# Routed experts in a one-core GNN and mixture-of-experts layer: tiles of 128 slots, rows gathered by GpSimd, two tiles in flight

## The chip, the cores and the metric

The kernel runs on 1 core of one Trainium2 chip. The metric is the device time of one execution in microseconds; three runs of the kernel before are given, and one further execution was taken with the hardware profiler. The engines are TensorE (PE; its weight loads are listed as PEld), VectorE (DVE), ScalarE (ACT), GpSimd (POOL) and SyncE (SP), which only issues DMAs. An L with a number is a line of the kernel before.

## The reference

One layer on 3125 nodes with 256 features: a graph convolution over 50000 edges, then a mixture of experts. All in float32. Cut to what the change touches:

```python
x = x + gnn(layernorm(x), ...)          # 50000 edges, not touched by the change but for side work
xn = layernorm(x)
shared = gelu(xn @ W1s + b1s) @ W2s + b2s           # 256 -> 1024 -> 256
rw = softmax(xn @ Wr)                               # 8 experts
topw, topi = top_k(rw, 2); topw = topw / sum(topw)
mask = sum(one_hot(topi, 8) * topw)
h = gelu(einsum('bsd,edf->bsef', xn, W1p) + b1p)    # each expert: 256 -> 1024 -> 256
priv = einsum('bsef,efd->bsed', h, W2p) + b2p
x = x + shared + einsum('bsed,bse->bsd', priv, mask)
```

Only two experts of a token have a gate that is not zero, so the kernel computes those two alone. It pads the nodes to 3200 (25 node tiles of 128).

## The kernel before

There are five blocks, one after the other, each with a program for every engine: nodes, edges, update, shared expert, routed experts. Every product of the experts is made from three matmuls of the one-pass type float32r, since each operand is split into a high and a low part (`whi`/`wlo` of the weights, `xhi`/`xlo` of the columns, `hhi`/`hlo` of the hidden values): high x high, high x low, low x high.

**Slots.** In the shared block, VectorE works out the router and gives each (token, expert) pair a slot: an expert's slots are whole tiles of TOK = 256, at least LEAST = 3 tiles. `slots_d` in DRAM holds a whole row for each slot: 256 features, token number, gate (ROW = 258 words). It is filled with blank rows during the edge loop (SP, L517, one fill of 256 rows in each of 49 turns, behind the loads of the edge inputs `e_st` and `sh_st`). In the shared block SP loads the feature rows of each node tile twice (L1337), GpSimd copies position and gate next to them (L1404, L1406) and scatters them to `slots_d` by an indirect DMA (L1414), 50 of them in all.

**The routed block, tile by tile.** For each tile of 256 slots:
- SP loads the rows (L1679) into one buffer, as soon as VectorE has taken token numbers and gates from it (`meta_done`).
- TensorE transposes them, four times 128x128 (`turn`, L1837, in the middle of the tile before); ScalarE copies the result (L1735), VectorE splits it into `xhi` and `xlo` (L1768, L1770).
- TensorE computes the hidden values in 8 parts f of 128: 6 matmuls each, the weights' 128x128 piece stationary, 256 slots moving (`up_product`, L1259). ScalarE applies gelu (L1729), VectorE splits into `hhi` and `hlo` (L1777, L1781).
- Only after all 8 parts, TensorE computes the output: for every f and both halves m of the tile 3 matmuls, 128 slots stationary, 256 features of W2 moving (`down_product`, L1266).
- VectorE copies the token numbers, adds the bias and multiplies by the gate (L1799, L1800, L1803) into `ob[m]`; GpSimd adds the rows to `out` by an indirect DMA that accumulates (L1705), one after the other: it waits for each to land before it frees `ob[m]` (`ob_free`).

VectorE waits for that `ob_free` at the end of a tile, ahead of the next tile's work in its queue.

**Weights.** An expert's W1 and W2 (2 MB) go to `raw` in two DMAs, issued together (L1225, L1227), and are split in 8 pieces of 512 columns, ScalarE making `whi` (L1751) and VectorE `wlo` (L1818), four pieces in each of the first two tiles of the expert before. `whi` and `wlo` have two buffers each. `raw` takes the next expert's weights when all 8 pieces are split.

The experts run in a loop of pairs, the last two written out; an expert's first two tiles are written out, the others are a loop with its length from `counts_i`.

## Time and profile before

| what | us |
|---|---|
| median of 3 runs (lowest to highest) | 1528.34 (1524.47 to 1534.82) |
| the profiled execution | 1526.82 |
| its span, first to last instruction | 1524.9 |
| nodes, 0 to 60: TensorE busy | 32.8 |
| edges, 60 to 836: TensorE busy | 605.8 |
| update, 836 to 928: TensorE busy | 72.4 |
| shared expert, 928 to 1110: TensorE busy | 154.7 |
| routed experts, 1110 to 1509: TensorE busy | 367.4 |
| last adds, 1509 to 1525: TensorE busy | 0.4 |

Mean granted clock of TensorE over the span is 0.866 of its 2.4 GHz; it is granted at full (1.00) or half (0.50). The profile lists, for a stretch, an engine, a line or a tile, how long instructions took, how long the engine was idle before them and what ended the wait. Matmuls are pipelined, so the duration of one (0.28 us) is longer than the distance from one start to the next.

### The profile page before, as it was taken

The page shows a single profiled execution, that of the slowest core. Times are in us where ns is not written, and L with a number is a line of the kernel's source. Part 1 is how long each engine was busy: PE and PEld are TensorE (multiplying, and loading weights), DVE is VectorE, ACT ScalarE, POOL GpSimd, SP SyncE. Part 2 cuts the span into 40 slices and gives each one's busy share as a digit, 9 for nine tenths or more (in the row PEclk, how much of TensorE's full clock was granted, in tenths as well). Part 3 has the DMA queues.
Part 4 walks back from the last instruction along what each step waited for, and adds up shares of the span by engine and source line. Part 5 has one row for each costly group of instructions (what it writes and reads, how often), then busy time and mean ns, then how long its engine had stood idle before and what let it go on. Part 6 is the DMA issues. An engine that isn't in the chain of part 4 may idle for free. (4 is left out here: it accounts for less than half of the span.)

```text
span 1524.9 us, 30800 instructions
## 1 busy us (share of the span) xinstructions
PE 1233.6 (81%) x8929; PEld 1038.7 (68%) x8930; DVE 782.4 (51%) x1903; ACT 721.6 (47%) x2362; POOL 577.3 (38%) x595
## 2 busy tenths in 40 slices
PE   4628887888877778787888788888889889798995
PEld 3416665566655555565667567878889889798995
DVE  6504444444444444443456576433356656666764
ACT  4605555555555555554558356333343344343432
POOL 3354444445444545454540000553213224232332
PEclk9758778778788988888779897999999999899998
DMA  4332333233333323233323447454242433234222
GB/s 147 104 93 83 90 85 93 83 93 89 90 83 85 97 82 96 83 93 86 93 74 92 161 173 242 155 178 154 73 144 47 98 83 72 63 86 97 39 46 35
DMA packets 118076, 150.92 MB, mean 99 GB/s; under 512 B 29502, under 2 KB 97246, under 8 KB 117888
## 3 DMA queue, kind: packets, MB, share of 16 engines
q1 hardware_dynamic: 84528, 81.22, 17.3%
q0 software_dynamic: 29568, 65.62, 17.2%
q10 hardware_dynamic: 3920, 3.41, 0.7%
q8 instruction: 22, 0.36, 0.1%
q14 instruction: 38, 0.31, 0.1%
HBM read 104.55 MB, written 45.63 MB: 98 GB/s over the span
## 5 line engine op out<-in xcount | busy, mean ns | idle before, releaser
L706 PE MATMUL psY<-prod,hots 128*64 128x128 f32 x2352 | 374.8, 320 | 63.6 <-issue 62.8
L706 PEld LDWEIGHTS psY<-prod,hots 128*64 128x64 f32 x2352 | 325.5, 164 | 93.3 <-issue 93.3
L563 ACT ACTIVATE hots<-hot,sh_st 128x64 f32<-128x64 f32 x1568 | 384.8, 334 | 0.2 <-issue 0.2
L702 PE MATMUL psY<-prod,hots 128*64 128x256 f32 x784 | 286.8, 480 | 37.1 <-issue 30.2
L538 POOL DMA_INDIRECT x_wlo<-h_tab,src_sb x224 | 216.0, 964 | 209.3 <-DVE prod L610 138.7
L621 DVE SCALAR_TENSOR_TENSOR y_sb<-psY,mask,y_sb 128x256 f32 x196 | 85.7, 479 | 372.0 <-remote 338.4
L1705 POOL DMA_INDIRECT out_rows<-q_ob,q_index x58 | 123.3, 2126 | 316.4 <-DVE q_ob L1803 214.2
L538 POOL DMA_INDIRECT rows<-h_tab,src_sb x168 | 161.0, 959 | 160.7 <-DVE prod L610 112.7
L552 ACT ACTIVATE hid<-psE 128x256 f32<-128x256 f32 x98 | 37.2, 380 | 358.3 <-remote 289.4
L690 PE MATMUL psW<-fc_w,hid 64*128 64x256 f32 x784 | 146.7, 448 | 47.7 <-issue 47.5
L1266 PE MATMUL q_psB<-x_whi,q_hhi 128*128 128x256 f32 x464 | 141.1, 304 | 27.6 <-DVE q_hlo L1781 27.6
L1729 ACT ACTIVATE q_hf<-q_psA,q_b 128x256 f32<-128x256 f32 x232 | 109.7, 473 | 110.0 <-PE q_psA L1259 107.2
L702 PEld LDWEIGHTS psY<-prod,hots 128*64 128x64 f32 x784 | 97.5, 158 | 90.5 <-issue 82.0
L690 PEld LDWEIGHTS psW<-fc_w,hid 64*128 64x128 f32 x784 | 82.7, 207 | 97.0 <-issue 86.3
L1266 PE MATMUL q_psB<-x_whi,q_hlo 128*128 128x256 f32 x464 | 136.9, 295 | 0.0
L1266 PE MATMUL q_psB<-x_wlo,q_hhi 128*128 128x256 f32 x464 | 136.8, 295 | 0.0
L1259 PE MATMUL q_psA<-q_xhi,x_whi 128*128 128x256 f32 x464 | 132.3, 285 | 3.4 <-DVE q_xlo L1770 2.1
L1259 PE MATMUL q_psA<-q_xlo,x_whi 128*128 128x256 f32 x464 | 131.1, 282 | 0.0
L1259 PE MATMUL q_psA<-q_xhi,x_wlo 128*128 128x256 f32 x464 | 130.9, 282 | 0.0
L1266 PEld LDWEIGHTS q_psB<-x_whi,q_hhi 128*128 128x128 f32 x464 | 93.7, 202 | 30.3 <-issue 29.8
L681 PE MATMUL psE<-e_st,w 16*128 16x256 f32 x196 | 77.0, 474 | 27.7 <-DMA e_st<-in_ele_t 23.4
L1781 DVE TENSOR_TENSOR q_hlo<-q_hf,q_hhi 128x256 fp32r<-128x256 f32 x232 | 94.1, 416 | 0.0
(209 smaller groups left out, 2266.9 us busy)
## 6 DMA issues: line engine op xcount, KB each, us to landing
x_raw<-in_w SPq DMA_DIRECT2D x18, 1024.0 KB, 8.2
slots_d<-blank SPq DMA_DIRECT2D x49, 258.0 KB
x_slot_tile<-slots_d SPq DMA_DIRECT2D x30, 258.0 KB, 2.7
s_row<-xn_d SPq DMA_DIRECT2D x50, 128.0 KB
x_wlo<-h_tab,src_sb POOLq DMA_INDIRECT x224
x_sb<-in_x SPq DMA_DIRECT2D x5, 640.0 KB, 5.8
h_tab<-x_sb ACTq DMA_DIRECT2D x5, 640.0 KB, 3.3
u_x<-in_x SPq DMA_DIRECT2D x5, 640.0 KB, 7.2
```

What stands on the lines that cost most here:

```text
L538: pool.indirect_dma_start(out=rows[t % RING][:, c, :, :].rearrange("p a u -> p (a u)"), out_offset=None, in_=h_tab, in_offset=bass.Indirec ...
L563: ins = nc.scalar.activation(hots[p][:, c, n, :], hot[p][:, c, :], ACT.Copy, scale=sh_st[p][:, 4 * c + n:4 * c + n + 1])
L621: ins = nc.vector.scalar_tensor_tensor(out=acc, in0=psY[p][:, 0:FEAT], scalar=mask[:, half, at(j)], in1=acc, op0=ALU.mult, op1=ALU.add)
L681: nc.tensor.matmul(psE[p][:, 0:PART], w0[:], e_st[p][:], start=True, stop=True).then_inc(hid_done, 1)
L690: ins = nc.tensor.matmul(psW[p][:, c, :, :], hid[p][part, P * (c % 2):P * (c % 2) + P], fc_w[part, :, :], start=True, stop=True)
L702: nc.tensor.matmul(psY[p][0:SPAN, 0:FEAT], hots[p][:, c, 0, :], prod[p][:, c, 0:4, :].rearrange("p a u -> p (a u)"), start=(c == 0), stop= ...
L706: ins = nc.tensor.matmul(side[:, k::3 - k, :][:, 0:2, :], hots[p][:, c, k + 1, :], prod[p][:, c, 4::k + 1, :][:, 0:2, :], start=(c == 0 an ...
L1259: ins = nc.tensor.matmul(ps, w1_part(w, k, f), x(k), start=(n == 0), stop=(n == len(terms) - 1))
L1266: ins = nc.tensor.matmul(ps, h, w2_part(w, f), start=(f == 0 and n == 0), stop=(f == FC - 1 and n == 2))
L1705: pool.indirect_dma_start(out=out, out_offset=bass.IndirectOffsetOnAxis(ap=index[m][:], axis=0), in_=ob[m][:], in_offset=None, compute_op= ...
L1729: nc.scalar.activation(hf[f][:], psA[f % 4][:, 0:TOK], ACT.Gelu, bias=b1_st[:, f:f + 1]).then_inc(gelu_done, 1)
L1781: nc.vector.tensor_tensor(hlo[:, f, :], hf[f][:], hhi[:, f, :].bitcast(F32), ALU.subtract).then_inc(hlo_done, 1)
```

## The change

The diff does five things.

1. TOK becomes 128 (SUB = 1). A tile has one half; up matmuls move 128 columns, and a tile has two transposes. An expert has at least three tiles of 128.
2. `slots_d` holds two words for each slot, token and gate, place (slot mod 128) x PLACES + slot / 128, so that one DMA brings the whole table into SBUF (`meta_all`). It is filled in one DMA ahead of the edge loop. In the shared block SP's loads of rows and GpSimd's copies go; the 50 scatters carry 8 bytes for each slot. VectorE works out the places with some integer steps more.
3. GpSimd gathers a tile's rows from `xn_d` with an indirect DMA (`gather_rows`), into one buffer, after the transposes that read the buffer last (`turned`); in its loop the gather of tile d + 4 stands between the add of tile d and the wait for that add to land.
4. TensorE is staggered: in every step f of a tile it computes the down matmuls of the tile before and the up matmuls of this one. `xhi`, `xlo` and `psB` have two sides, chosen by a register (`side`). VectorE computes the output of a tile two tiles later, after its first steps. The columns are copied straight into `xhi` by ScalarE, and `xlo` is taken from PSUM.
5. W1 and W2 are loaded and split apart: W2 of an expert in that expert's own first tile, W1 of the next expert in the second, four pieces each, in the steps f = 4 to 7. All eight experts are written out.

```diff
-TOK = 256
+TOK = P
...
+    slots_d = dram("slots_d", (SLOTS, 2), I32)
 
     with ExitStack() as whole:
...
             sp.wait_ge(blank_set, 1)
-            sp.dma_start(out[NPAD:NPAD + P, :], blank[:, 0:FEAT]).then_inc(z_out, 16)
+            for dst in (out, v["xn_d"]):
...
+            load_w1(sp, raw, v["w1"], 0, w_in)
+            load_w2(sp, raw, v["w2"], 0, w_in)
+            sp.wait_ge(z_out, 16 * 3)
...
+            for t in range(NT):
+                g = t // GROUP
+                if t % GROUP == 0 and g > 1:
+                    pool.wait_ge(sent[g % 2], 32 * GROUP * (g // 2))
+                pool.sem_inc(send_go, 1)
+                for k in range(2):
+                    pool.indirect_dma_start(
+                        out=slots_d, out_offset=bass.IndirectOffsetOnAxis(ap=pos_i[:, t, k:k + 1], axis=0),
+                        in_=meta_i[:, t, k, :], in_offset=None).then_inc(sent[g % 2], 16)
+
+            pool.wait_ge(sent[0], 32 * GROUP * ((NG + 1) // 2))
+            pool.wait_ge(sent[1], 32 * GROUP * (NG // 2))
+            pool.dma_start(meta_all[:].rearrange("p n m c -> p (n m) c"), slots_d.rearrange("(p n) c -> p n c", p=P)
+                           ).then_inc(meta_in, 16)
+            pool.wait_ge(meta_in, 16)
+            gather_rows(nc, pool, v, 0)
...
+def gather_rows(nc, pool, v, s):
+
+    index, rows, meta_all = v["slot_index"], v["slot_rows"], v["meta_all"]
+    for m in range(SUB):
+        ins = pool.tensor_copy(index[:, m:m + 1], meta_all[:, at(s), m, 0:1].rearrange("p o c -> p (o c)"))
+    ins.then_inc(v["index_set"], 1)
+    pool.wait_ge(v["index_set"], s + 1)
+    pool.sem_inc(v["gather_go"], 1)
+    for m in range(SUB):
+        pool.indirect_dma_start(
+            out=rows[:, m, :], out_offset=None, in_=v["xn_d"],
+            in_offset=bass.IndirectOffsetOnAxis(ap=index[:, m:m + 1], axis=0)).then_inc(v["rows_in"], 16)
...
+            for e in range(3, EXPERTS + 1):
+                sp.wait_ge(w1_lo, (e - 2) * HALF_W)
+                load_w1(sp, raw, w1, e, w1_in)
+                sp.wait_ge(w2_lo, (e - 2) * HALF_W)
+                load_w2(sp, raw, w2, e, w2_in)
...
         def _(pool):
...
+            def add(d, m):
+
+                pool.wait_ge(ob_done, d * SUB + m + 1 + 2 * SUB)
+                pool.sem_inc(add_go, 1)
+                pool.indirect_dma_start(
+                    out=out, out_offset=bass.IndirectOffsetOnAxis(ap=index[m][:], axis=0),
+                    in_=ob[m][:], in_offset=None, compute_op=ALU.add).then_inc(added, 16)
+
+            def landed(d, m):
+
+                pool.wait_ge(added, (d * SUB + m + 1) * 16)
+                pool.sem_inc(ob_free, 1)
+
+            def rows_of(s):
+
+                pool.wait_ge(turned, s)
+                gather_rows(nc, pool, v, s)
+
+            all_but_two = pool.value_load(counts_i[0:1, 2 * EXPERTS:2 * EXPERTS + 1], min_val=LEAST * EXPERTS - 2,
+                                          max_val=TILES - 2)
...
+            for s in range(1, 4):
...
-                tile(first)
-                tile(second(first))
-                further(pool, n, first, tile)
-
-            experts(pool, expert)
+                    add(d, m)
+                    if m == 0:
+                        rows_of(within(d + 4, TILES + 1))
+                    landed(d, m)
+            for d in range(2):
...
+            def columns(s):
+
+                side = act.snap(s % 2)
+                act.wait_ge(turned, s + 1)
+
+                act.wait_ge(xlo_done, s + 1)
+                nc.scalar.activation(xhi[:, at(side), :, :].rearrange("p o k n -> p (o k n)"), psX[:, 0:KC * TOK], ACT.Copy
+                                     ).then_inc(xhi_done, 1)
...
+                    if f == 1:
+                        columns(s + 1)
+                    if after is not None and f >= FC - HALF_W:
+                        after(f - (FC - HALF_W))
...
+                tile(first, e, split_w2 if e > 0 else None)
+                tile(within(first + 1), e, split_w1 if e + 1 < EXPERTS else None)
...
+            def output(s, e):
+
+                side = dve.snap(s % 2)
+                done = within(s - 2)
+                dve.wait_ge(ob_free, s * SUB + SUB)
+                dve.wait_ge(down_done, s + 1)
+                for m in range(SUB):
+                    nc.vector.tensor_copy(index[m][:], meta_all[:, at(done), m, 0:1].rearrange("p o c -> p (o c)"))
+                    nc.vector.tensor_tensor(biased[:, m, :], psB[:, at(side), m, :].rearrange("p o f -> p (o f)"),
+                                            b2_sb[:, e + 1, :], ALU.add).then_inc(biased_done, 1)
+                for m in range(SUB):
+                    dve.wait_ge(biased_done, s * SUB + m + 1)
+                    nc.vector.tensor_scalar(ob[m][:], biased[:, m, :],
+                                            meta_all[:, at(done), m, 1:2].rearrange("p o c -> p (o c)").bitcast(F32),
+                                            None, ALU.mult).then_inc(ob_done, 1)
...
+            def tile(s, e, done=None, after=None):
...
+                    if f == 0 and done is not None:
+                        output(*done)
+                    if f == 2:
+                        split_x(s + 1)
+                    if after is not None and f >= FC - HALF_W:
+                        after(f - (FC - HALF_W))
...
+                tile(first, e, (first, e - 1) if e > 0 else None, split_w2 if e > 0 else None)
+                tile(within(first + 1), e, (within(first + 1), e - 1) if e > 0 else None,
+                     split_w1 if e + 1 < EXPERTS else None)
...
+            def down(s, e, f, side):
+                h = e % 2
+                pe.wait_ge(hlo_done, s * FC + f + 1 + FC)
+                if f == 0:
+
+                    pe.wait_ge(ob_done, s * SUB + SUB)
+                for m in range(SUB):
+                    for k, (a, w) in enumerate(((hhi, whi[1 - h]), (hhi, wlo[1 - h]), (hlo, whi[1 - h]))):
+                        ins = nc.tensor.matmul(psB[:, at(side), m, :].rearrange("p o f -> p (o f)"),
+                                               a[:, f, P * m:P * m + P], w2_part(w, f),
+                                               start=(f == 0 and m == 0 and k == 0), stop=(f == FC - 1 and k == 2),
+                                               skip_group_check=True)
+                if f == FC - 1:
+                    ins.then_inc(down_done, 1)
...
+            def tile(s, e, done=None):
+
+                h = e % 2
+                side = pe.snap(s % 2)
+                if done is not None:
+                    done_side = pe.snap(done[0] % 2)
+                for f in range(FC):
+                    if done is not None:
+                        down(*done, f, done_side)
+                    if f == 0:
+                        pe.wait_ge(xlo_done, s + 2)
+                    pe.wait_ge(gelu_done, s * FC + f + 1)
+                    up_product(nc, psA[f % 4][:, 0:TOK], whi[1 - h], wlo[1 - h],
+                               lambda k: xhi[:, at(side), k, :].rearrange("p o n -> p (o n)"),
+                               lambda k: xlo[:, at(side), k, :].rearrange("p o n -> p (o n)"), f).then_inc(up_done, 1)
+                    if f == 1:
+                        turn(s + 1)
...
+            for e in range(EXPERTS):
+                n, first = extent(pe, e)
+                if e > 0:
+                    pe.wait_ge(w1_lo, e * HALF_W)
+                    pe.sem_inc(begun, 1)
+                tile(first, e, (within(first - 1), e - 1) if e > 0 else None)
+                if e > 0:
+                    pe.wait_ge(w2_lo, e * HALF_W)
+                    pe.sem_inc(begun, 1)
+                tile(within(first + 1), e, (first, e))
+                further(pe, n, first, lambda s, e=e: tile(s, e, (within(s - 1), e)))
+            last = within(first + n - 1)
+            side = pe.snap(last % 2)
+            for f in range(FC):
+                down(last, EXPERTS - 1, f, side)
```

## Rows read from the trace of the kernel before

**Rows 1.** Busy time by stage: shared stage, routed stage (then clock, DMA share, GB/s).
```profile
928.00:1110.00 182.00, 154.70 (x1084) 152.19 (x1084) 78.75 (x194) 76.25 (x169) 62.47 (x127) 0.91 0.48 154
1110.00:1509.00 399.00, 367.44 (x2902) 361.64 (x2903) 252.29 (x785) 154.38 (x326) 120.20 (x56) 0.94 0.33 77
```

**Rows 2.** Chain that ended last: start us, us, what.
```profile
1133.82 9.32 DMA out_rows<-q_ob,q_index
...
1418.59 8.65 DMA out_rows<-q_ob,q_index
...
1485.79 5.63 PE q_psA L1259 x48
...
1494.30 0.44 PE q_psX L1837 x4
1494.74 2.88 PE q_psB L1266 x24
1497.61 5.63 PE q_psA L1259 x48
```

**Rows 3.** Timeline of TensorE: start us, us, what; up matmuls of 320 and 256 columns.
```profile
1000.05 0.31 PE L1259 MATMUL s_psA<-cols_lo,x_whi 128*128 128x320 f32 x1
...
1005.92 0.31 PE L1259 MATMUL s_psA<-cols_hi,x_wlo 128*128 128x320 f32 x1
...
1254.90 0.28 PE L1259 MATMUL q_psA<-q_xhi,x_wlo 128*128 128x256 f32 x1
...
1257.38 0.28 PE L1259 MATMUL q_psA<-q_xhi,x_wlo 128*128 128x256 f32 x1
```

**Rows 4.** Instructions of one line: duration ns min/median/max, first and last start.
```profile
L1259 PEld LDWEIGHTS q_psA<-q_xhi,x_whi x464: 186/188/330, 1113.3 to 1502.6; 128*128 128x128 f32 x155
L1053 PEld LDWEIGHTS u_psX<-u_xT,u_wr x100: 85/90/138, 860.9 to 926.2; 128*8 128x8 f32 x100
L1837 PEld LDWEIGHTS q_psX<-ident,x_slot_tile x120: 138/141/231, 1110.3 to 1506.2; 128*128 128x128 f32 x120
```

**Rows 5.** The adds (page, line, timeline) and a gather with its landing (timeline).
```profile
L1705 POOL DMA_INDIRECT out_rows<-q_ob,q_index x58 | 123.3, 2126 | 316.4 <-DVE q_ob L1803 214.2
L1705 POOL DMA_INDIRECT out_rows<-q_ob,q_index x58: 1549/1550/5987, 1128.5 to 1515.9; - x58
1515.92 1.55 POOL L1705 DMA_INDIRECT out_rows<-q_ob,q_index  x1 [3.56 <-DMA out_rows<-q_ob,q_index]
64.26 0.96 POOL L538 DMA_INDIRECT x_wlo<-h_tab,src_sb  x1 [0.30 <-issue]
67.53 0.96 DVE L606 TENSOR_TENSOR prod<-psW,x_wlo 128x768 f32<-128x768 f32 x1 [3.67 <-DMA x_wlo<-h_tab,src_sb]
```

**Rows 6.** Instructions of one line: duration ns min/median/max, first and last start.
```profile
L1777 DVE CAST q_hhi<-q_hf x232: 274/286/611, 1116.4 to 1503.8; 128x256 fp32r<-128x256 f32 x116
L1781 DVE TENSOR_TENSOR q_hlo<-q_hf,q_hhi x232: 405/417/468, 1117.0 to 1504.3; 128x256 fp32r<-128x256 f32 x116
L1818 DVE TENSOR_TENSOR x_wlo<-x_raw,x_whi x56: 679/685/691, 1118.5 to 1435.4; 128x512 fp32r<-128x512 f32 x56
L1751 ACT ACTIVATE x_whi<-x_raw x56: 619/624/631, 1116.8 to 1430.2; 128x512 fp32r<-128x512 f32 x56
L1729 ACT ACTIVATE q_hf<-q_psA,q_b x232: 458/474/478, 1115.0 to 1503.3; 128x256 f32<-128x256 f32 x116
```

**Rows 7.** A pause (timeline), and two stretches at half clock (columns as rows 1).
```profile
1259.48 0.38 PE L1266 MATMUL q_psB<-x_whi,q_hhi 128*128 128x256 f32 x1 [1.82 <-DVE q_hlo L1781]
1110.30:1117.10 6.80, 4.85 (x22) 4.45 (x23) 2.12 (x7) 2.05 (x5) 0.00 (x0) 0.50 0.99 336
1260.60:1263.60 3.00, 3.00 (x16) 3.00 (x16) 2.31 (x9) 0.00 (x0) 0.29 (x1) 0.50 0.24 36
```

**Rows 8.** The edge inputs' tile e_st: who waited for it (us, times).
```profile
  PE psE L681: 23.4, 14
```

**Rows 9.** Register operations ahead of VectorE's L621: duration ns min/median/max.
```profile
L621 DVEq FUSED_REGOPS  x196: 57/75/123, 110.9 to 835.1; - x196
```

More of the change, by code:

```diff
@@ L46 @@
 WW = KC * HID + FC * FEAT
[L47 removed]
+assert NG * GROUP == NT and T % 2 == 0
 C_S = float(np.float32(np.sin(np.pi / 8.0)))
@@ L1293, in shared_block @@
         ob = sb("s_ob", [P, GROUP, FEAT])
-        row = [[sb(f"s_row{j}{k}", [P, ROW]) for k in range(2)] for j in range(GROUP)]
-        pos_st = [sb(f"s_pos{j}", [P, 2], I32) for j in range(GROUP)]
         TALL = [P, NT, EXPERTS]
@@ L1328, in _ @@
         def _(sp):
-            def load_rows(turn, group):
-                first = [sp.snap((group * GROUP + j) * P) if turn is not None else (group * GROUP + j) * P
-                         for j in range(GROUP)]
-                for j in range(GROUP):
-                    if turn is not None:
-                        sp.wait_ge(row_free, turn * GROUP + j + 1)
-                    for k in range(2):
-                        sp.dma_start(row[j][k][:, 0:FEAT], xn_d[at(first[j], P), :]).then_inc(row_in[j], 16)
             def load_xnew(tile):
@@ L1632, in routed_block @@
         block = ctx.enter_context(nc.Block())
-        def experts(eng, expert):
-            def one(e, h):
-                n = eng.value_load(counts_i[0:1, at(e)], min_val=LEAST, max_val=TILES)
-                first = eng.value_load(counts_i[0:1, at(e + EXPERTS)], min_val=0, max_val=TILES - LEAST)
-                expert(e, h, n, first)
-            with eng.Fori(0, EXPERTS // 2 - 1) as pair:
-                one(pair * 2, 0)
-                one(pair * 2 + 1, 1)
-            one(EXPERTS - 2, 0)
-            one(EXPERTS - 1, 1)
+        HALF_W = PIECES // 2
@@ L1650, in further, with within, extent @@
+        def within(value, most=TILES - 1):
+            return nc.s_assert_within(value, 0, most, skip_runtime_bounds_check_because=
+                                      "the experts' tiles add up to TILES at most")
+        def extent(eng, e):
+            n = eng.value_load(counts_i[0:1, e:e + 1], min_val=LEAST, max_val=TILES)
+            first = eng.value_load(counts_i[0:1, EXPERTS + e:EXPERTS + e + 1], min_val=LEAST * e, max_val=TILES - LEAST)
+            return n, first
         def further(eng, n, first, tile):
@@ L1652, in further @@
             with eng.Fori(2, n) as i:
-                tile(nc.s_assert_within(first + i, 0, TILES - 1, skip_runtime_bounds_check_because=
-                                        "the experts' tiles add up to TILES at most"))
-        def second(first):
-            return nc.s_assert_within(first + 1, 0, TILES - 1, skip_runtime_bounds_check_because=
-                                      "every expert has its first two tiles")
-        def splits_next(e):
-            return not (isinstance(e, int) and e == EXPERTS - 1)
@@ L1755, in expert @@
                 act.sem_inc(begun, 1)
-                further(act, n, first, tile)
-            experts(act, expert)
+                further(act, n, first, lambda s, e=e: tile(s, e))
         @block.vector
@@ L1823, in expert @@
                 dve.sem_inc(begun, 1)
-                further(dve, n, first, tile)
-            experts(dve, expert)
+                further(dve, n, first, lambda s, e=e: tile(s, e, (s, e)))
+            output(first + n, EXPERTS - 1)
+            output(first + n + 1, EXPERTS - 1)
         @block.tensor
         def _(pe):
-            pe.sem_inc(down_done, SUB)
             def turn(s):
-                pe.wait_ge(rows_in, (s + 1) * 16)
+                pe.wait_ge(rows_in, (s + 1) * SUB * 16)
+                pe.wait_ge(xlo_done, s + 1)
```

284 lines of the change are left out of this document (101 added, 183 removed).

## The prediction

> **What bounds the kernel now.** I read first the busy time by stage [rows 1]. The diff touches the routed experts (1110 to 1509 us), and in passing the edge stage (60 to 836) and the shared expert (928 to 1110). In the routed stage TensorE is busy 367 of 399 us at a mean granted clock of 0.94; VectorE, the next, 252.
>
> Next the chain that ended last [rows 2]. A tile of the last expert shows the pace without disturbance: 5.63 us for 48 up matmuls, 2 x 2.88 for 48 down matmuls, 0.44 for four transposes, 11.82 us from one first matmul to the next (1485.79 to 1497.61). 29 tiles (464 loads of a kind, 16 a tile [rows 4]) at 11.82 make 343 us. The other 56 are disturbance: the chain has landings of the output add of 8 to 10 us, ten between 1133.8 and 1427, the first and the last shown, and after each TensorE waits for VectorE and then runs for some us at half clock (0.50) [rows 7]. So at most some 56 us are to be won from a better pipeline, and only while the work on TensorE doesn't grow.
>
> **What TensorE's work becomes.** Tiles: the router's choices, worked out from the reference's inputs, are 835, 813, 745, 750, 751, 774, 774 and 808 tokens; the 75 padded nodes go to experts 0 and 1. In 256s and at least three that is 4, 4, 3, 3, 3, 4, 4, 4 = 29, as the trace has. In 128s it is 8, 7, 6, 6, 6, 7, 7, 7 = 54: 6912 slots instead of 7424, 7% less.
>
> Down matmuls keep their form (128 slots stationary, 256 columns moving): 24 a tile. Up matmuls don't: the 128x128 piece of weights is stationary and the slots move. There are still 48 a tile, so 54 x 48 = 2592 for 29 x 48 = 1392, each with its own weight load, and only 128 columns move. All turns on the price of such a pair. The trace has none: this number type moves 256 or 320 columns everywhere.
> - Now: 21 intervals of 256-column pairs take 2.48 us, 118 ns each; 40 intervals of 320-column pairs take 5.87 us, 147 ns [rows 3]. At 2.4 GHz 256 and 320 columns are 107 and 133 ns, so each has some 12 ns on top.
> - Lower end: if only columns count, the slope of 29 ns for 64 columns gives 118 - 58 = 60 to 62 ns.
> - The load: its duration at the slowest minus the fastest is what doubling the cycle adds, so cycles / 2.4. Weights of this type, 128 columns: 330 - 186 = 144 ns, 346 cycles; 8 columns of f32: 138 - 85 = 53 ns, 127 cycles; for transposes, 128 columns: 231 - 138, 223 cycles [rows 4]. The first two give 219 cycles for 120 columns, 1.8 a column, so 234 cycles or 97 ns of pure loading for 128 columns (an estimate from these rows), while a transpose's loads need half. At 256 columns such a load hides behind the matmul before; at 128 (53 ns of columns) it can't.
> - Upper end of that case: no gain at all, 118. I take 97 and the same 12 on top: 110 ns. Far end: four times the column rate, as when the type loses its single pass, 213 ns.
>
> And the addresses: buffers now change sides with a register (side = s % 2), in the moving operand of every up matmul and the target of every down matmul; no matmul of the trace has a register in its address. On VectorE each such operand is a register operation of 57 to 123 ns, median 75, ahead of the instruction [rows 9]. TensorE's sequencer can run them ahead of the pair that works, so I cost them at nothing under 110 ns a pair; if issuing doesn't overlap, a pair takes 75 plus its own issue (bounds 0 and 75 more, 72 pairs a tile; I stay at 0, since a register operation is shorter than a pair).
>
> So a tile is 48 x 0.110 + 24 x 0.118 + 2 x 0.11 = 8.33 us, 54 of them 450 us where 343 stood. The work of the bound engine grows by 107 us, which is more than all the disturbance there is.
>
> Here the Trainium skill speaks otherwise: "TensorE: Matmul & The Clock Gate", section "Back-to-back issue gap", gives 81 ns for a sustained load and matmul of 128 columns and 131 ns for 512. This trace's 320 columns already take 147 ns, so it doesn't agree with the second figure; of the first it shows nothing. By 81 ns TensorE's part of a tile would be an estimated 6.94 us, not 8.33, and the gain or loss would be decided by the loop that comes next.
>
> **What else is on the path of a tile.** The gather. Rows have one buffer, and on GpSimd the gather of tile d+4 stands behind the add of tile d, which waits for VectorE's output(d) in tile d+2, after its second up group; TensorE needs those rows one tile later, after its second up group. The loop: gelu 0.6 (0.24 wait as now, 0.36 for half the columns of 0.47), two VectorE steps 0.21 + 0.28 (from 0.29 and 0.42 at 256), output 0.92 (0.15, 0.42 and 0.35 as now), add issue 1.55, index copy and gaps 0.8, gather from issue to landing 3.27 (64.26 to 67.53 in the edge stage [rows 5]): 7.6 us. It is below 8.33 by 0.7, so hidden, but no faster TensorE could go under it. The two VectorE terms and the gelu are scaled from 256- and 512-element rows [rows 6]. GpSimd's issue, though, is stretched in some tiles: up to 5.99 us instead of 1.55, and the mean of the 58 is 2.13, so 33 us of excess in all [rows 5], mostly in tiles that split weights. Splits stay 56 in number, four in each of an expert's first two tiles.
>
> Stalls I put on the path: before the second tile of experts 1 to 7 TensorE waits for the last split of W2, which comes after the last up group: 0.24 + 0.36 + 0.62 (ScalarE's piece) + 0.69 (VectorE's) + 0.1 = 2.0 us, 7 times, 14; late gathers: the 33 us over 14 splitting tiles are 2.4 each, less the 0.7 of cover 1.7, in the 7 tiles that split W1, 12 (in the 7 others those 2.0 us cover it). Together 26, bounds 0 and 60. Behind GpSimd's wait for an add stand only the next gather and add. A pause of 1.82 us was followed by 3 us at 0.50 [rows 7], 1.5 lost; if some 5 of these 14 pauses do that it is 8 (bounds 0 and 24). VectorE and ScalarE have 5.2 and 3.5 us of work in a tile, 8 and 6 in one that splits: under 8.33.
>
> **Earlier stages.** Out go the fills of slots_d beside the edge loop, the loads of rows (two for each of 25 node tiles) and three small GpSimd copies a node tile in the shared stage; the 50 scatters stay, with 8 bytes a slot for 1032. TensorE waited 23.4 us for edge inputs behind those fills, 14 times [rows 8]: the gain there lies between 0 and 23; for the shared stage, whose row loads stand ahead of a group's store on SP's queue, 0 to 9, a third of the 27 us in which TensorE is not busy there (182 less 155 [rows 1]). I take -8 for both: arithmetic sets the pace. The new integer steps of the slot table (about eight small VectorE operations, some 2 us) run once, and the gather of tile 0 is done long before 1110: cost nothing; without that cover, 2 us.
>
> **The sum.** 1110.3 (first transpose) + 1.6 (its columns copied and split; 3.0 now, to 1113.3 [rows 4]) + 449.8 + 3.4 (half clock in the first 6.8 us, as now [rows 7]) + 26 + 8 + 14.1 (from TensorE's end to the end: the last two adds still come one after the other, 1.1 + 0.9 + 5.1 + 0.9 + 9.0 behind the last up group, less the 2.8 of the last down matmuls; 5.1 is an add's period and 9.0 its issue to the end of the span [rows 5]; 15.5 now) - 8 = 1605. With 1.9 us around the span (1526.8 against 1524.9) 1607; the median of the runs is 1.5 above the profiled one: **1609 us**, 5.3% slower.
>
> **Rivals.**
> - *Loads don't bind, and the gather loop is short.* Pairs at 62 ns make a tile 6.03 on TensorE; with a loop of 6.2 the stage is 335 us, the total 1494, faster. For it: background loads might run two deep. Against: the cycles of a load [rows 4], and the loop of 7.6. It decides below a tile of 6.5 us.
> - *Loads don't bind, the gather loop does.* 54 x 7.6 = 410: 1569; at a loop of 6.5 to 7.1 within 1% of now. The wait moves to TensorE's transposes, on a gather's landing. By the 81 ns that the Trainium skill's page (above, the same section) gives, it is this case too.
> - *TensorE's sequencer binds*: 75 ns of register operation and up to as much again for issuing load and matmul, for all 72 pairs. At 140 ns a pair a tile is 10.3 us, 54 are 556: 1715. It decides from 110 ns a pair on. For it: the 75 ns [rows 9]; against: nothing else of TensorE's work waits on those registers.
> - *The type is slow under 256 columns* (213 ns, tile 13.3): 718 us, and the 34 of stalls and clock are covered: 1843. For it: the kernel before never goes below 256 columns. Against: a load is the only thing in the rows that gets relatively dearer.
> - *Not ahead at all*: GpSimd's issue stretched in every tile (loop 7.6 + 4.4 = 12.0): 648 us, which holds the 26 of stalls: 1781. For it: one row buffer; against: the median issue is an undisturbed 1.55.
>
> **Chances.** Forecast 0.58; first rival 0.09 (faster); second 0.12, of which 0.06 ends within 1% and 0.06 slower; third (sequencer) 0.10; fourth (slow type) 0.07; fifth 0.04. Faster by over 1% 0.09, same 0.06, slower 0.85; 1% is about what a measurement of this kernel can tell (its three runs spread over 0.7%). Within the forecast, pairs of 97 to 118 ns (-34, +21), stalls and clock (-34, +50) and the earlier stages (-24, +8) would at their extremes reach 1517 and 1688. The range takes in the second and third rival too, 1515 to 1745, and leaves out the first, fourth and fifth, 0.20.
>
> **What would show it.** Right: up pairs spaced 105 to 118 ns at full clock while 128 columns move, TensorE busy over 90% of a routed stage of 470 to 500 us, some 8.4 us a tile in an expert's later tiles, waits at the transposes below 1 us outside the splits. Wrong: pairs near 62 ns and TensorE idle before its transposes (then the second rival, or the first if the loop is short); pairs of 130 ns or more with register operations between them (third); near 213 (fourth); a period of 10 or more with GpSimd's issue at 4 to 6 us (fifth); or an edge stage shorter by over 20 us.

## The result, and the profile after

The changed kernel is slower: a ratio of 1.112 to the kernel before (95% interval 1.106 to 1.119). Its median is 1747.98 us (1698.67 to 1757.85, ten runs), that of the kernel before, run beside it, 1529.74. In eight of the ten runs the granted clock was lower than in the profiled execution (0.81 to 0.83 for 0.84), at 1733 to 1758 us; the ratio leaves these out and rests on the two others, the median takes them in, and what they lost beyond the profiled execution left no trace. The profiled execution took 1701.23 us with a span of 1699.4; it is what the prediction's sum, 1607, is to be held against: 94 us more.

Busy time by stage, shared and routed (columns as in [rows 1]: TensorE, its loads, VectorE, ScalarE, GpSimd, then granted clock, DMA share, GB/s):

```profile
928.00:1138.00 210.00, 161.66 (x1108) 154.51 (x1106) 81.06 (x204) 80.29 (x180) 52.22 (x55) 0.83 0.24 77
1138.00:1682.00 544.00, 516.19 (x3990) 513.26 (x3991) 283.37 (x1133) 208.92 (x543) 151.95 (x162) 0.88 0.24 55
```

TensorE is busy 95% of the routed stage, but its mean clock went from 0.94 to 0.88; the shared stage is longer, with more idle time (210 less 162, where it was 182 less 155) and a lower clock (0.83 for 0.91). Neither is what the change was priced by. What it was priced by is in the timeline of TensorE, at full clock: three up matmuls that move 128 columns, and between them the transposes of three tiles in a row (start, us, what).

```profile
1386.02 0.44 PE L1833 MATMUL q_psX<-ident,x_slot_rows 128*128 128x128 f32 x2
...
1394.47 0.42 PE L1833 MATMUL q_psX<-ident,x_slot_rows 128*128 128x128 f32 x2
...
1400.27 0.28 PE L1277 MATMUL q_psA<-q_xlo,x_whi 128*128 x1
1400.38 0.28 PE L1277 MATMUL q_psA<-q_xhi,x_wlo 128*128 x1
1400.50 0.27 PE L1277 MATMUL q_psA<-q_xhi,x_whi 128*128 x1
...
1402.89 0.41 PE L1833 MATMUL q_psX<-ident,x_slot_rows 128*128 128x128 f32 x2
```

110 to 120 ns from one up matmul to the next, and 8.45 and 8.42 us from tile to tile: the forecast's 110 ns and "some 8.4 us a tile". The loads of weights last what they did in [rows 4] (186/192/337).

The waits of TensorE in the routed stage, and GpSimd's for VectorE's output (us in total, times, longest):

```profile
POOL out_rows L1669 <- DVE q_ob L1781: 327.5, 53, 12.6
PE q_psB L1846 <- DVE x_wlo L1806: 19.4, 7, 2.8
```

Seven times TensorE waits for the last split of W2, 2.75 to 2.85 us each; otherwise it waits only at the stage's start. GpSimd waits for VectorE, not the other way round. Now the clock. The chain around the first of the seven pauses (start, us, what):

```profile
1224.29 0.63 PE q_psA L1277 x6
...
1228.62 0.61 DVE x_wlo L1806
1229.23 0.47 issue
1229.70 0.63 PE q_psB L1846 x3
1230.33 1.21 PE q_psA L1277 x6
...
1233.46 0.45 PE q_psX L1833 x2
...
1249.16 0.45 PE q_psX L1833 x2
```

After the pause six up matmuls take 1.21 us for 0.63, and a tile 15.70 (1233.46 to 1249.16). The clock by stretches shows how long (columns as above):

```profile
1141.10:1161.60 20.50, 15.61 (x73) 15.43 (x74) 4.56 (x21) 4.12 (x12) 2.31 (x4) 0.51 0.33 105
1161.60:1229.90 68.30, 65.49 (x572) 65.08 (x572) 40.41 (x163) 29.95 (x78) 20.96 (x23) 1.00 0.22 45
1229.90:1250.30 20.40, 20.40 (x99) 20.40 (x99) 7.95 (x29) 6.52 (x16) 2.80 (x3) 0.51 0.32 85
...
1301.50:1322.00 20.50, 20.50 (x100) 20.50 (x100) 8.01 (x29) 6.52 (x16) 2.81 (x3) 0.51 0.31 86
...
1363.00:1369.80 6.80, 5.25 (x25) 5.26 (x26) 2.01 (x8) 1.12 (x3) 0.00 (x0) 0.52 0.52 167
...
1550.70:1584.80 34.10, 34.10 (x165) 34.10 (x164) 12.73 (x49) 9.83 (x25) 5.70 (x6) 0.50 0.18 45
...
1629.20:1632.60 3.40, 3.40 (x20) 3.40 (x20) 1.46 (x6) 1.09 (x3) 0.00 (x0) 0.55 0.02 5
```

One stretch at half clock at the stage's start and one behind each of the seven pauses (one of 6.8 and one of 20.5 us are between the rows shown): 133 us at half clock, in which TensorE is 100% busy most of the time. In the routed stage of the kernel before there are nine such stretches, of 3.4 to 6.8 us each (two of them in [rows 7]), although its pauses, of 1.8 to 5.0 us, are no shorter on the whole; the longest, of 4.97 us, ends inside one of 6.8 us (timeline and stretch of the kernel before):

```profile
1201.76 0.58 PE L1266 MATMUL q_psB<-x_whi,q_hhi 128*128 128x256 f32 x1 [4.97 <-DVE q_hlo L1781]
...
1199.10:1205.90 6.80, 4.14 (x19) 4.14 (x20) 5.79 (x21) 0.00 (x0) 2.24 (x2) 0.50 0.28 58
```

The other part, the shared stage, is seen by holding three engines' timelines side by side (start, us, what, idle time before it and what ended it): GpSimd, scattering to the slot table, then TensorE, then VectorE.

```profile
973.03 0.98 POOL L1401 DMA_INDIRECT slots_d<-meta_i,pos_i  x1 [0.30 <-issue]
...
1035.65 0.97 POOL L1401 DMA_INDIRECT slots_d<-meta_i,pos_i  x1 [0.31 <-issue]
...
1004.27 0.37 PE L1284 MATMUL s_psB<-x_whi,s_hhi 128*128 128x256 f32 x1 [1.52 <-issue]
1006.37 0.37 PE L1284 MATMUL s_psB<-x_wlo,s_hhi 128*128 128x256 f32 x1 [1.72 <-issue]
1007.77 0.58 PE L1284 MATMUL s_psB<-x_whi,s_hlo 128*128 128x256 f32 x1 [1.03 <-issue]
1028.33 0.58 PE L1284 MATMUL s_psB<-x_whi,s_hhi 128*128 128x256 f32 x1 [19.97 <-DVE s_ob L1480]
...
1027.38 0.42 DVE L1477 TENSOR_TENSOR s_biased<-s_psB,x_b 128x256 f32<-128x256 f32 x1 [38.80 <-remote]
```

From 971.5 to 1036.6 GpSimd issues all 50 scatters in one row, one each 1.27 us. Some 12 us into the row TensorE slows down: but for bursts of a few matmuls it starts one each 0.7 to 3 us, inside one product and waiting for nothing that the profile shows ("issue"). VectorE does nothing for 38.8 us, although the 24 matmuls whose result it takes ended at 989.6; TensorE then waits 20 us for VectorE. Some us after the row ends, both run at their pace again. VectorE's program also waits at that place for a load and a store that SP issued at 968.1 and 967.7, and the profile doesn't say which wait ended last; but the DMA engines moved next to nothing meanwhile (stretch, columns as above: DMA share 0.02), so their bandwidth was not what was short.

```profile
996.00:1028.00 32.00, 3.82 (x9) 2.44 (x9) 0.58 (x2) 0.00 (x0) 24.38 (x26) 0.50 0.02 1
```

In the kernel before, copies and waits for landings and for row loads break the scatters up into tens (GpSimd, the last two tens):

```profile
1040.87 0.96 POOL L1414 DMA_INDIRECT slots_d<-s_row,s_pos  x1 [0.30 <-DMA slots_d<-s_row,s_pos]
...
1065.37 0.97 POOL L1414 DMA_INDIRECT slots_d<-s_row,s_pos  x1 [18.86 <-DMA s_row<-xn_d]
```

### The profile page after: what moved, and what is told of

The parts are those of the page before. It is cut to its first block and busy times, and to the rows that moved or that the text cites. A ratio compares the mean times of both kernels' runs of the same rounds, so it can differ in the third digit from the quotient of the medians.

```text
span 1699.4 us, 35003 instructions
## 1 busy us (share of the span) xinstructions
PE 1394.2 (82%) x10023; PEld 1186.6 (70%) x10023; DVE 814.1 (48%) x2255; ACT 776.7 (46%) x2578; POOL 595.5 (35%) x629
## 5 line engine op out<-in xcount | busy, mean ns | idle before, releaser
L1718 ACT ACTIVATE q_hf<-q_psA,x_b 128x128 f32<-128x128 f32 x432 | 158.7, 367 | 321.6 <-PE q_psA L1277 277.6
L621 DVE SCALAR_TENSOR_TENSOR y_sb<-psY,mask,y_sb 128x256 f32 x196 | 85.5, 478 | 359.5 <-remote 346.2
L1277 PE MATMUL q_psA<-q_xlo,x_whi 128*128 x864 | 256.2, 297 | 0.0
L1277 PE MATMUL q_psA<-q_xhi,x_wlo 128*128 x864 | 256.1, 296 | 0.0
L1277 PE MATMUL q_psA<-q_xhi,x_whi 128*128 x864 | 231.0, 267 | 1.3 <-DVE q_xlo L1756 1.3
L1762 DVE CAST q_hhi<-q_hf 128x128 fp32r<-128x128 f32 x432 | 100.9, 234 | 246.8 <-ACT q_hf L1718 235.4
L1669 POOL DMA_INDIRECT out_rows<-q_ob,q_index x54 | 86.4, 1600 | 333.6 <-DVE q_ob L1781 327.5
L1277 PEld LDWEIGHTS q_psA<-q_xhi,x_wlo 128*128 128x128 f32 x864 | 184.5, 214 | 0.0
L1277 PEld LDWEIGHTS q_psA<-q_xhi,x_whi 128*128 128x128 f32 x864 | 183.0, 212 | 1.6 <-issue 1.6
L1277 PEld LDWEIGHTS q_psA<-q_xlo,x_whi 128*128 128x128 f32 x864 | 183.3, 212 | 0.0
L1846 PE MATMUL q_psB<-x_whi,q_hhi 128*128 128x256 f32 x432 | 156.9, 363 | 20.0 <-DVE x_wlo L1806 19.4
```

The lines of the kernel that those rows point to most:

```text
L621: ins = nc.vector.scalar_tensor_tensor(out=acc, in0=psY[p][:, 0:FEAT], scalar=mask[:, half, at(j)], in1=acc, op0=ALU.mult, op1=ALU.add)
L1277: ins = nc.tensor.matmul(ps, w1_part(w, k, f), x(k), start=(n == 0), stop=(n == len(terms) - 1))
L1669: pool.indirect_dma_start(out=out, out_offset=bass.IndirectOffsetOnAxis(ap=index[m][:], axis=0), in_=ob[m][:], in_offset=None, compute_op= ...
L1718: nc.scalar.activation(hf[f][:], psA[f % 4][:, 0:TOK], ACT.Gelu, bias=b1_sb[:, e + 1, f:f + 1]).then_inc(gelu_done, 1)
L1762: nc.vector.tensor_copy(hhi[:, f, :], hf[f][:]).then_inc(hhi_done, 1)
L1846: ins = nc.tensor.matmul(psB[:, at(side), m, :].rearrange("p o f -> p (o f)"), a[:, f, P * m:P * m + P], w2_part(w, f), start=(f == 0 and ...
```

## The experiments

Each ratio is against the kernel before, run on the same chip; there that took 1546 to 1553 us. e3 computes each up matmul's columns twice, e12 those of the first expert alone, and nobody reads the second copy; nothing is left out anywhere. Theories A and B are named in the expectation of each run.

**e1: the splits earlier in the tile.** On ScalarE and VectorE:

```diff
-if after is not None and f >= FC - HALF_W:
-    after(f - (FC - HALF_W))
+if after is not None and 1 <= f <= HALF_W:
+    after(f - 1)
```

> The changed kernel, with the four pieces of W2 (and of W1) split in the steps f = 1 to 4 of a tile, not 4 to 7. The changed kernel's profiled run took 1701 us; 19.4 us of its routed stage are seven pauses of 2.75 to 2.85 us in which TensorE waits for the last split of W2, and each is followed by 3.4 to 34 us at half clock (113 us in all, so some 56 lost). Theory A, the pause brings the clock down: without it neither is left, 19 + 56 = 75 us less, 1620 to 1640 us, and the routed stage at a granted clock over 0.95. Theory B, the clock falls by itself because matmuls of 128 columns stream little: only the 19 us go, 1680 us, and half-clock stretches of 7 to 34 us stay in the routed stage.

Measured 1.134 [1.124, 1.144], median 1788.82 (1747.61 to 1822.28; the profile is of the longest run): slower than the change, and neither theory's number. The waits for W2 are gone, but TensorE waits as long for gathers. With the splits done earlier, SP loads the next W2 (L1242) earlier, here 0.12 us behind a gather, and the transposes get the rows 6.1 us after the gather's issue; in the change a gather lands after 2.8 us (median). At 1264.2, 1479.9 and 1548.6 it is the same. That the load holds the gather up is argued from this (waits, then the timeline, then one stretch at half clock):

```profile
PE q_psX L1833 <- DMA x_slot_rows<-xn_d,x_slot_index: 21.6, 9, 4.3
```
```profile
1336.00 1.01 POOL L1588 DMA_INDIRECT x_slot_rows<-xn_d,x_slot_index  x1 [0.81 <-POOL x_slot_index L1583]
...
1336.12 0.37 SPq L1242 DMA_DIRECT2D x_raw<-in_w  x1
...
1342.12 0.69 PE L1833 MATMUL q_psX<-ident,x_slot_rows 128*128 128x128 f32 x2 [3.19 <-DMA x_slot_rows<-xn_d,x_slot_index]
```
```profile
1340.10:1422.00 81.90, 79.89 (x377) 79.89 (x378) 25.87 (x105) 19.21 (x51) 14.05 (x15) 0.50 0.15 34
```

So the pause only moved, and the half clock behind it lasted up to 82 us in this longest run. This alone doesn't tell A from B: it was no test of "no pause".

**e2 and e6: the scatters with waits between them.** e2 waits for each pair, e6 for each four:

```diff
-if t % GROUP == 0 and g > 1:
-    pool.wait_ge(sent[g % 2], 32 * GROUP * (g // 2))
+if t > 0:                       # e6: if t % 2 == 0 and t > 0
+    ...                         # until the pairs before t have landed
```

> The changed kernel, with each pair of scatters to the slot table waiting until the pair before has landed, in place of 50 in a row. In the changed kernel they run from 971 to 1037 us with 1.27 us from one to the next; from 991 to 1043 VectorE and TensorE stand still or issue a matmul each 0.7 to 3 us, and the routed stage begins 28 us later than in the kernel before. Theory A, the unbroken run of scatter issues holds up the other engines: paced, the shared stage gets back 25 to 40 us, 1660 to 1676 us. Theory B, each scatter costs the others its share whatever the pace: 1695 to 1705 us, with the loss spread over 971 to 1090.

> The changed kernel, with the scatters to the slot table issued four at a time: four, wait until they have landed, the next four. With two at a time (the run e2) the shared stage ran without pauses of TensorE over 0.8 us, but the scatters ended at 1100 and TensorE waited 22.6 us for the first gather, with 72 us at half clock around it. Theory A, an unbroken row of issues is what holds the others up, and four in a row are short enough: the scatters end before 1085, the routed stage begins at 1088 to 1100, the time is 1650 to 1670 us. Theory B, four in a row hold them up nearly as 50 do: the routed stage begins at 1115 or later, 1680 us or more.

Measured: e2 1.112 [1.103, 1.120], e6 1.102 [1.090, 1.114]. In both the shared stage runs at full clock without a pause (first e2, with what follows it, then e6):

```profile
947.70:1091.00 143.30, 141.13 (x1073) 140.92 (x1071) 77.60 (x195) 73.42 (x164) 49.88 (x48) 1.00 0.31 97
1091.00:1162.60 71.60, 49.94 (x234) 49.49 (x235) 17.21 (x67) 13.91 (x36) 10.99 (x16) 0.50 0.21 65
```
```profile
954.70:1101.40 146.70, 142.00 (x1071) 140.91 (x1070) 77.32 (x194) 69.42 (x163) 55.28 (x54) 1.00 0.31 102
```

From its first up matmul to the first transpose of the routed stage it is 149.7 us in e6 (950.3 to 1100.0), 204.7 in the change (935.3 to 1140.0), 182.1 in the kernel before. So it is the unbroken row that holds the others up, not the number of scatters: theory A's mechanism in both, and in e6 with a larger gain in this stage than expected. e2 loses it again: its scatters end at 1100, TensorE waits 22.6 us for the first gather with the clock at half for 71.6 us from within that wait on, and behind the seven pauses for W2, which it keeps, the clock is at half for 147 us where the change has 113. The longest of these stretches, behind a pause of 2.75 us:

```profile
1466.60:1521.20 54.60, 54.13 (x256) 54.14 (x256) 18.27 (x72) 13.58 (x35) 8.55 (x10) 0.50 0.21 53
```

In e6 the routed stage starts early, and the profiled run took 1662.54 us, as expected. Its three other runs took 1697.73 to 1733.66 us, and the ratio, which rests on two of these, does not set e6 apart from the change: the gain in the stage is shown, a gain in time only in one run. That the others lost it in the half clock behind the pauses, which e6 keeps, is argued and not shown.

**e3: the same columns twice.**

```diff
-up_product(nc, psA[f % 4][:, 0:TOK], ..., lambda k: xhi[:, at(side), k, :]..., ...)
+up_product(nc, psA[f % 4][:].rearrange("p (o n) -> p o n", n=TOK)[:, 0:2, :], ..., lambda k: xhi[:, at(side), k, :].to_broadcast([P, 2, TOK]), ...)
```

> The changed kernel, with each up matmul moving its 128 columns twice (256 columns, the second copy into a part of the bank that nobody reads), so that TensorE streams twice the columns under the same weight loads; the pauses stay. Pairs should be 118 ns for 110: 2592 x 8 = 21 us more at full clock. Theory A, the clock comes back late after a pause because matmuls of 128 columns leave the array half idle: half-clock stretches of 3.4 to 7 us after each pause as in the kernel before, some 40 us less lost, so 1675 to 1690 us although the work is more. Theory B, how long the clock stays down has nothing to do with the columns: 1720 to 1735 us, with half-clock stretches up to 34 us.

Measured 1.092 [1.085, 1.099], median 1685.99: more work on TensorE, and faster than the change (1.112). The waits are the same to the tenth; the clock isn't (waits, then stretches):

```profile
PE q_psB L1846 <- DVE x_wlo L1806: 19.4, 7, 2.8
```
```profile
1241.90:1245.30 3.40, 3.40 (x16) 3.40 (x17) 0.23 (x1) 0.37 (x1) 0.00 (x0) 0.51 0.71 223
1245.30:1364.80 119.50, 113.27 (x953) 112.54 (x951) 69.55 (x275) 51.07 (x132) 38.29 (x39) 1.00 0.27 58
```

Behind the seven pauses stand four stretches of 3.4 us and three times none, 14 us where the change has 113. Theory A. The undisturbed tile took 8.73 to 8.75 us, 0.33 more: 7 ns for each of 48 pairs.

**e4: the change with tiles of 256** (`TOK = 256`).

> The changed kernel with TOK = 256: 29 tiles, up matmuls of 256 columns, and all the rest of the change (two tiles in flight, gather by GpSimd, table of tokens and gates, weights in halves). Theory A, the tile size is what costs in the routed stage: it begins 28 us late as in the changed kernel, TensorE's work is again 29 x 11.8 = 343 us, pauses 7 x 2.8 to 4 = 20 to 28, half clock 15, in all 1525 to 1550 us. Theory B, the pipeline itself costs (the gather behind the adds, registers in addresses): the routed stage stays above 450 us, 1620 us or more.

Measured 1.015 [1.008, 1.022], median 1565.99: 16 us above theory A's range and far below theory B's. Its routed stage, from first up matmul to TensorE's end, is 384 us (1154.6 to 1538.5), for 396 in the kernel before, although it has the same seven pauses (22.5 us in all); what makes it slower is the shared stage, 203.5 us for 182.1, with the same unbroken row of scatters. So the tile size is what costs in the routed stage, as theory A has it.

**e5: the weights a tile ahead.** W1 of the next expert in an expert's first tile, W2 in the second; the counts of the waits follow.

```diff
-tile(first, e, split_w2 if e > 0 else None)
-tile(within(first + 1), e, split_w1 if e + 1 < EXPERTS else None)
+tile(first, e, split_w1 if e + 1 < EXPERTS else None)
+tile(within(first + 1), e, split_w2 if e + 1 < EXPERTS else None)
```

> The changed kernel, with an expert's W1 split in the first tile of the expert before and its W2 in the second, four pieces each in the steps 4 to 7 (in the changed kernel: W1 in the second tile of the expert before, W2 in its own first). So no matmul is left that waits for a split, and the gather loop is as before. The earlier split within the tile (the run e1) only moved the pause: TensorE waited 3 us for late gathers in its place, and half-clock stretches of 20 to 82 us followed. Theory A, each pause of some 3 us brings the clock down and 128-column work brings it back late: without pauses the routed stage is 54 x 8.33 = 450 us and 5 to 15 of half clock, and the whole 1610 to 1635 us, or 0.92 to 0.94 of the changed kernel's time. Theory B, the clock falls without a pause too: half-clock stretches of 100 us and more in sum stay in the routed stage, 1670 us or more.

Measured 1.066 [1.058, 1.074], median 1652.38. The seven pauses are gone and none took their place. The routed stage:

```profile
1148.80:1203.40 54.60, 48.27 (x226) 47.72 (x226) 18.81 (x68) 15.61 (x39) 6.33 (x9) 0.50 0.32 100
1203.40:1640.20 436.80, 432.35 (x3774) 429.44 (x3773) 264.77 (x1067) 193.34 (x504) 146.21 (x154) 1.00 0.27 55
```

One stretch at half clock at the start, and then 437 us of 128-column work at full clock without a break. So the clock doesn't fall by itself (theory B is out); it falls behind pauses. The gain is below the 75 us of theory A because this run's first stretch is 54.6 us, for 20.5 in the change.

**e7, e8: both repairs, at 256 and at 128** (e5's and e6's edits; `TOK`).

> The changed kernel with TOK = 256, the weights split a tile ahead as in e5 and the scatters by four as in e6. If the pauses, the scatters and the tile size are the whole of the loss: routed stage begins at 1090, 29 x 11.8 = 343 us of TensorE without pauses, 5 of half clock, 17 behind it, 1455 to 1480 us, 0.95 to 0.97 of the kernel before. Rival: the output add or the gather takes the place of the pauses at 256 too (two of each a tile, one after the other on GpSimd), and the time stays at 1520 us or above.

> The same as e7 with tiles of 128, so that the two differ in TOK alone. If a pair of 128 columns costs 110 ns for 118 and nothing else differs: 450 for 343 us, 107 us more than e7, 1555 to 1585 us. Rival: the smaller tile costs more than its matmuls because the clock stays down longer in it, over 150 us more than e7, or less than 80 because its end and its gathers are shorter.

Measured: e7 0.962 [0.953, 0.972], 1498.88 us, faster than both kernels; e8 1.039 [1.032, 1.047], 1611.21. They differ in one number of the source and by 112 us. In e8 the start of the stage is again at half clock, and the rest is full (timeline: the first transposes 48 tiles apart; then stretches):

```profile
1179.55 0.41 PE L1834 MATMUL q_psX<-ident,x_slot_rows 128*128 128x128 f32 x2
...
1589.18 0.42 PE L1834 MATMUL q_psX<-ident,x_slot_rows 128*128 128x128 f32 x2
```
```profile
1101.10:1172.70 71.60, 65.64 (x308) 65.09 (x308) 24.30 (x91) 19.29 (x49) 9.29 (x13) 0.50 0.27 80
1172.80:1602.80 430.00, 423.05 (x3692) 420.11 (x3691) 259.18 (x1045) 189.65 (x494) 143.56 (x151) 1.00 0.27 56
```

409.63 us for 48 tiles, 8.53 each with all their splits. e7 stays 20 us above the expected 1455 to 1480: there TensorE waits 14.5 us for gathers, which GpSimd issues behind its adds.

**e9, e10: the second tile's rows transposed in step 6 of the first tile, not in step 1**, in e7 and e8.

```diff
-if f == 1:
+if f == turn_at:        # 6 in the very first tile, else 1
     turn(s + 1)
```

> The kernel of run e7 (tiles of 256, weights a tile ahead, scatters by four), with one more pause taken out: in the first tile of all, the rows of the second tile are transposed in step 6 and not in step 1, so that their gather has time to land (in e7 TensorE waited 3.2 us for it, with 13.7 us at half clock around the stage's start). Theory A, each pause of 3 us and the half clock behind it is paid in full: 3 + 5 us less than e7, a ratio to the kernel before of 0.950 to 0.965. Theory B, it is hidden by the adds, whose chain ends last in e7: the same as e7 within 0.3%.

> The kernel of run e8 (tiles of 128, weights a tile ahead, scatters by four), with the same edit as e9. In e8 TensorE waited 3.65 us for the second gather and then ran at half clock for 72 us, of which some 36 are lost; after that it ran 430 us at full clock without a break. Theory A, that one pause is what it costs: 35 to 40 us less than e8, a ratio to the kernel before of 1.010 to 1.025, and the routed stage 455 to 465 us from its first up matmul. Theory B, the clock falls at the start of the routed stage whether TensorE pauses for 3.65 us or only for the 3.5 us before the first transpose: the same as e8 within 1%.

Measured: e9 0.966 [0.962, 0.970], no gain over e7. Its first wait (3.2 us in e7) is gone, but the waits for later gathers grew from 11.3 to 16.4 us, so e9 tells little of either theory. e10 took 1613.11, 1616.84, 1850.3 and 2324.8 us; beside it the kernel before took 1545 to 1554 and once 1820.63, so there is no interval. By the first two it is the same as e8: theory B. The wait of 3.65 us is gone, and the clock is still at half for 81.8 us:

```profile
1093.50:1175.30 81.80, 79.57 (x373) 78.91 (x373) 27.85 (x108) 22.27 (x57) 11.96 (x15) 0.50 0.24 71
```

It falls at 1093.7, before the first transpose at 1093.80, and in e8 at 1101.3, before the first transpose at 1102.23 and the wait that e10 takes out. So the 3.5 us between the two blocks are enough.

**e11: the kernel before, its tens of scatters cut into fours.**

```diff
+if j in (2, 4):
+    pool.wait_ge(sent[j - 2], 32 * (g + 1))
+    pool.wait_ge(sent[j - 1], 32 * (g + 1))
```

> The kernel before, with its scatters (ten in a row for each group of five node tiles) issued four at a time, each four waiting until the last have landed. In the kernel before TensorE is idle for 27 of the 182 us of the shared stage. Theory A, unbroken rows of scatter issues hold up the other engines there too: 10 to 25 us less, a ratio of 0.984 to 0.993. Theory B, the pauses of the shared stage of the kernel before come from the loads of rows on SP's queue: no change, 0.997 to 1.003, or slightly slower.

Measured 0.988 [0.984, 0.992], theory A: its shared stage went from 182.1 to 160.5 us (954.9 to 1115.4). What is left of waits in it is a DMA's and a buffer's, no longer "issue":

```profile
PE s_psA L1259 <- DMA cols_lo<-xT_d: 6.2, 1, 6.2
PE s_psB L1266 <- DVE s_ob L1496: 3.7, 1, 3.7
```

**e12: e8 with the columns twice in the first expert's eight tiles alone** (e3's edit where `e == 0`).

> The kernel of run e8 (tiles of 128, weights a tile ahead, scatters by four), with the columns moved twice (256 columns, the copy unread) in the up matmuls of the first expert's eight tiles alone. In e8, and in e10 without the late second gather too, the clock fell to half for 72 and 82 us when the routed stage began, and stayed full for over 420 us after that. Theory A, streaming more columns brings the clock back sooner: 7 to 14 us of half clock at the start in place of 72 to 82, 29 to 37 us back, less 8 x 48 x 8 ns = 3 us for the longer pairs, so 1572 to 1588 us or 0.97 to 0.98 of e8's ratio of 1.039. Theory B, it comes back after its own time: 72 to 82 us of half clock again, the same as e8 or slower by up to 10 us.

Measured 1.024 [1.020, 1.028], median 1590.9:

```profile
1101.70:1115.30 13.60, 7.63 (x33) 6.97 (x34) 1.86 (x8) 2.23 (x6) 2.32 (x4) 0.50 0.64 217
1115.40:1579.50 464.10, 456.71 (x3966) 453.64 (x3965) 280.93 (x1127) 206.29 (x537) 150.98 (x159) 1.00 0.27 58
```

13.6 us at half clock for 71.6, with the same pauses ahead and the same work otherwise; the seven other profiles with 128 columns have 20.5 to 82 us there, e3 13.7. Theory A in its clock; of the time it gave 20 us, a ratio 0.985 times e8's where 0.97 to 0.98 was expected.

## Why the prediction was right and wrong

The direction and the reason for it were right, the size wasn't. By the terms of the sum, against the profiled execution:

- **A tile's work: right.** 110 ns a pair and 8.33 us a tile forecast, 110 to 120 and 8.42 to 8.45 seen; with the tiles that split, 8.53 (e8), so 54 tiles are 461 us for 450: +11. That the load of the weights binds, as argued from the slowest and fastest loads of [rows 4], fits this, and so does the half clock, at which a pair takes 1.21 / 6 us, twice as long: an issue of fixed time would not. No run takes the load out by itself. The first and second rival (62 ns) are not what the trace shows, nor are the third (a register operation before a pair) and the fourth (213 ns). The Trainium skill's 81 ns for 128 columns ("TensorE: Matmul & The Clock Gate", section "Back-to-back issue gap") is not what it shows either. e7 and e8 show that the tile size alone costs 112 us; the forecast had 107 for the matmuls, but a part of the 112 is e8's longer half clock, and against it stand e7's waits for gathers.
- **The gather loop: right.** It is hidden in a tile of 8.4 us: GpSimd waits 327 us for VectorE's output, and late gathers cost 4.4 us, only at the start, where 12 were put on seven tiles. The fifth rival is out.
- **The W2 pauses: right in place and number, a little small.** 7 x 2.77 = 19.4 us for 7 x 2.0 = 14. With the late gathers 24 for 26.
- **The clock behind the pauses: this step failed.** "If some 5 of these 14 pauses do that it is 8 (bounds 0 and 24)", with 3.4 more at the start: 11.4 in all. The 3 us at half clock came from [rows 7], behind a pause in 256-column work, and were carried over to 128-column work unchanged, and for five of 14 pauses only. Measured: from the first up matmul (1141.77) to TensorE's end (1683.16) are 541.4 us; less 461 of tiles and 24 of pauses, 57 are left for the clock: +46. The check from the other side: 133 us at half clock, a tile of 15.70 for 8.4, so 0.465 lost of each, 62 us, a part of which lies in the pauses. e3 and e12 show that it is the 128-column work after the pause that keeps the clock down, e5 and e8 that without a pause it doesn't fall.
- **The earlier stages: wrong sign.** "I take -8 for both: arithmetic sets the pace" (bounds -32 and 0). The first up matmul came at 1141.77, for a forecast 1103.9: +38. 23 us of it are the shared stage, 204.7 for 182.1 us, because the 50 scatters, freed of copies and row loads, form one unbroken row. The prediction counted them as staying and priced only their bytes; that copies and waits had been breaking the row up, and that a row slows the other engines, was missed, although the same thing stood in the kernel before (e11 takes 20 us out of it). Another 8 us are the gain that did not come. The shared stage's start is 7 us later in the change; the edge inputs are waited for 14.9 us now, for 23.4 [rows 8], and this didn't shorten the edge stage. For the 7 us no run here has an explanation; on other chips that start varied from 944 to 958, 954.9 in the kernel before with its scatters cut (e11).
- **The tail:** 16.2 for 14.1: +2.

Together 11 - 2 + 46 + 38 + 2 = 95, the difference within 1 us. The bounds of the clock (24) and of the earlier stages (0 at most) both excluded what came. The forecast's own extremes, 1517 to 1688, do not reach the profiled execution; the range reached up to 1745 only for the third rival, a sequencer that binds, and that is not what happened. That 1701 lies inside it is luck.

## What to carry to other kernels

Price a pause of TensorE together with the clock that follows it, and take that clock from work of the new shape: here 2.8 us of waiting cost some 7.5 more (113 us at half clock behind seven pauses, 0.465 lost of each), and moving unread columns was cheaper than leaving it. Before shrinking what moves under a weight load, compare the columns' time with the load's: below that point a smaller tile multiplies the loads and gains nothing. When a change takes the waits out of a row of GpSimd's indirect DMAs, look at what the other engines do during that row, and put waits back, every four here; with that and the weights split a tile ahead, the pipeline of this change at 256 slots a tile beats the kernel before by 3.8%.

## What the hardware showed that was not expected

- After the same pause of 2.75 to 2.85 us the clock stays at half for 3.4 to 34 us in the change, and up to 54.6 us in e2, while TensorE is all but fully busy with pairs of 128 columns, and for 0 to 3.4 us with the same pairs moving 256 (e3). Without a pause 128-column work keeps the full clock for 437 us.
- Pairs of 128 columns gain 7 ns, not half, over pairs of 256; at half clock a tile of them takes 1.87 times as long (15.70 for 8.4).
- An unbroken row of 50 indirect scatters at one each 1.27 us held up matmuls inside a product, and VectorE for 38.8 us, with the DMA engines 2% busy; with four in a row and waits of 1.9 us and more between them TensorE paused nowhere in the stage for over 0.7 us. What exactly they wait for is open: the profile calls it "issue" and "remote", and no run here separates the descriptors from the issuing.
